# Transposing the gathered tokens of a mixture-of-experts layer by DMA instead of on TensorE, with a fourth PSUM bank for the middle layer

## The diff under test

TensorE's transposes of the gathered tokens, and the copies of them by ScalarE and VectorE, are taken out in all 15 blocks. SyncE issues a transposing DMA per group of 128 tokens, from `xg` to `xgT`, as soon as the group's gather has landed and all first-layer matmuls of the block before are done. PSUM bank 4, no longer used by the transposes, becomes the fourth bank of the first layer.

```diff
-HBANK = (0, 1, 7)
+HBANK = (0, 1, 7, 4)
...
-            def gather_flips(b, j):
-                n = 2 * NG * b + j
-                g, part = divmod(j, 2)
-                if n >= 2:
-                    (pe.wait_ge(a_xg, n // 2) if part == 0 else pe.wait_ge(v_xg, n // 2))
-                for k in range(KC):
-                    i = pe.transpose(ph[4 + part][:, k * 128:(k + 1) * 128],
-                                     xg[:, g, part * D + k * 128:part * D + (k + 1) * 128], idb[:, :])
-                i.then_inc(p_xg, 1)
...
-                if n >= 3:
-                    pe.wait_ge(a_hh, n - 2)
+                if n >= 4:
+                    pe.wait_ge(a_hh, n - 3)
...
-                        mm = pe.matmul(pb[HBANK[n % 3]][:, :].shape_from_register(live), w[:, s, cols],
+                        mm = pe.matmul(pb[HBANK[n % 4]][:, :].shape_from_register(live), w[:, s, cols],
...
             pe.wait_ge(v_map, 1)
-            for g in range(NG):
-                pe.wait_ge(d_xg[g], 16)
-                gather_flips(0, 2 * g)
-                gather_flips(0, 2 * g + 1)
...
                         if u == 0:
-                            pe.wait_ge(a_xg, NG * (b + 1))
-                            pe.wait_ge(v_xg, NG * (b + 1))
+                            pe.wait_ge(d_gT, 16 * NG * (b + 1))
...
-                    if b + 1 < NB and 20 <= u < 20 + 2 * NG:
-                        if u % 2 == 0:
-                            pe.wait_ge(d_xg[(u - 20) // 2], 16 * (b + 2))
-                        gather_flips(b + 1, u - 20)
...
-            def xg_evac(b, g):
-                act.wait_ge(p_xg, 2 * (NG * b + g) + 1)
-                act.activation(xgT[:, 0, :, g * 128:(g + 1) * 128],
-                               ph[4].rearrange("p (k t) -> p k t", k=KC), AF.Copy).then_inc(a_xg, 1)
...
-                dve.tensor_copy(xgT[:, 1, :, g * 128:(g + 1) * 128],
-                                ph[5].rearrange("p (k t) -> p k t", k=KC)).then_inc(v_xg, 1)
...
             def tokens(b):
                 gp.wait_ge(d_tb, 16 * NG * (b + 1))
                 if b:
-                    gp.wait_ge(p_xg, 2 * NG * b)
+                    gp.wait_ge(d_gT, 16 * NG * b)
...
+            gT = xgT[:, :, :, :].rearrange("p a k t -> p (a k) t")
+            for b in range(NB):
+                if b:
+                    sp.wait_ge(p_h, HC * b)
+                for g in range(NG):
+                    sp.wait_ge(d_xg[g], 16 * (b + 1))
+                    sp.dma_start(out=gT[:, :, g * 128:(g + 1) * 128], in_=xg[:, g, :],
+                                 transpose=True).then_inc(d_gT, 16)
```

More of the change, by code:

```diff
@@ L164, in build_program @@
     a_fh, v_fl = sem("a_fh"), sem("v_fl")
-    p_xg, a_xg, v_xg = sem("p_xg"), sem("a_xg"), sem("v_xg")
+    d_gT = sem("d_gT")
     p_h, a_g, a_hh, v_hl = sem("p_h"), sem("a_g"), sem("a_hh"), sem("v_hl")
@@ L634, in gelu @@
                     act.wait_ge(v_hl, n - 1)
-                act.activation(hst[:, n % 2, :], pb[HBANK[n % 3]][:, :], AF.Gelu,
+                act.activation(hst[:, n % 2, :], pb[HBANK[n % 4]][:, :], AF.Gelu,
                                bias=bb[:, b % 2, m:m + 1]).then_inc(a_g, 1)
@@ L638, in gelu @@
                     unit_done(act, b * NU - 1)
-                act.activation(hh[:, m, :], pb[HBANK[n % 3]][:, :], AF.Gelu,
+                act.activation(hh[:, m, :], pb[HBANK[n % 4]][:, :], AF.Gelu,
                                bias=bb[:, b % 2, m:m + 1]).then_inc(a_hh, 1)
@@ L651, in _ @@
             hi(1)
-            for g in range(NG):
-                xg_evac(0, g)
             for q in range(NQ):
@@ L666, in _ @@
                     y_evac(b, (u - 18) // 2)
-                if b + 1 < NB and 21 <= u < 21 + 2 * NG and u % 2:
-                    xg_evac(b + 1, (u - 21) // 2)
             y_evac(NB - 1, KC - 1)
@@ L956, in lo @@
                 dve.tensor_sub(wl[:, q % NSPL, :], stg[:, q % NSTG, :], wh[:, q % NSPL, :]).then_inc(v_fl, 1)
-            def xg_evac(b, g):
-                dve.wait_ge(p_xg, 2 * (NG * b + g) + 2)
-                dve.tensor_copy(xgT[:, 1, :, g * 128:(g + 1) * 128],
-                                ph[5].rearrange("p (k t) -> p k t", k=KC)).then_inc(v_xg, 1)
             def h_lo(b, m):
@@ L989, in _ @@
                     ys(b, (u - 19) // 2)
-                if b + 1 < NB and 22 <= u < 22 + 2 * NG and u % 2 == 0:
-                    xg_evac(b + 1, (u - 22) // 2)
             ys(NB - 1, KC - 1)
```

## The computation

```python
def ffn(x, Wr, W1, b1, W2, b2):            # DIM 1024, H 4096, E 8, K 2
    x_flat = x.reshape(-1, 1024)
    w, ind = jax.lax.top_k(x_flat @ Wr, 2)
    w = jax.nn.softmax(w, axis=-1)
    combine = jnp.einsum('tke,tk->te', jax.nn.one_hot(ind, 8), w)
    def body(acc, params):
        W1e, b1e, W2e, b2e, ce = params
        h = jax.nn.gelu(x_flat @ W1e + b1e, approximate=False)
        y = h @ W2e + b2e
        return (acc + ce[:, None] * y, None)
    out, _ = jax.lax.scan(body, jnp.zeros_like(x_flat), (W1, b1, W2, b2, combine.T))
    return out

x = x + attention(layernorm(x), Wq, Wk, Wv, Wo)
x = x + ffn(layernorm(x), Wr, W1, b1, W2, b2)
```

## Baseline

| what | before |
|---|---|
| time, 3 runs | 4220.49 us median (4205.93 to 4893.77) |
| the profiled execution: its own time | 4205.07 us |
| its span on the slowest core (core 2) | 4203.3 us |
| spans of the 8 cores | 4185.3 to 4203.3 us, granted clock 0.987 to 0.989 |
| PE busy | 4056.3 us (97%) |
| DVE, ACT, POOL busy | 2168.0 (52%), 2037.0 (48%), 898.2 us (21%) |
| DMA moved | 627.24 MB, mean 149 GB/s; weights' queue 567.55 MB, 40.9% of 16 engines |
| chain that ended last | PE 87%; L449 32%, L432 27%, L407 1%; DMA stg<-w,wix 2% |

### Profiler output for the unedited kernel

One profiled execution on the slowest core, in us unless ns is written; L12 is line 12 of the kernel. 1 busy time (PEld: TensorE's weight loads), 2 busy tenths in 40 slices (PEclk: granted clock), 3 DMA queues, 4 the chain that ended last, 5 costly groups with the idle time before them and its releaser, 6 DMA issues.

```text
span 4203.3 us, 75489 instructions; the slowest of 8 cores (4185.3 to 4203.3 us)
## 1 busy us (share of the span) xinstructions
PE 4056.3 (97%) x32835; PEld 3062.0 (73%) x32975; DVE 2168.0 (52%) x2814; ACT 2037.0 (48%) x2201; POOL 898.2 (21%) x712
## 2 busy tenths in 40 slices
PE   6999999999994999999999999999999999999997
PEld 3444555555552888888988888888884458989886
DVE  5333455445544645555565555655553325565563
ACT  4333233333322746566575664756554326566572
POOL 0000000000002314234242342423412103243221
PEclk9999999999996999999999999999999999999999
DMA  5110000000003557566675665757664326575663
GB/s 184 46 46 26 16 31 31 21 31 26 31 26 97 199 178 232 168 244 212 218 237 168 251 210 212 235 168 252 203 219 149 113 100 206 188 250 188 235 210 111
DMA packets 106025, 627.24 MB, mean 149 GB/s; under 512 B 13472, under 2 KB 15328, under 8 KB 44256
## 3 DMA queue, kind: packets, MB, share of 16 engines
q0 software_dynamic: 89856, 567.55, 40.9%
q1 hardware_dynamic: 15840, 54.84, 3.9%
HBM read 569.65 MB, written 52.72 MB: 148 GB/s over the span
## 4 chain that ended last, share of the span: by engine, by line
PE 87%; DVE 4%; issue 3%; DMA 3%; POOL 2%; ACT 2%; SPq 0%; DVEq 0%; ACTq 0%; POOLq 0%
PE pb L449 32%; PE pb L432 27%; PE pb L192 20%; DMA stg<-w,wix 2%; PE pb L198 1%; PE pb L407 1%; PE pb L244 1%; PE pb L461 1%; PE pb L236 1%; PE pb L221 1%; PE pb L247 1%; POOL stg L1025 1%; POOL xg L1017 1%; ACT L502 0%; POOL y L1034 0%
## 5 line engine op out<-in xcount | busy, mean ns | idle before, releaser
L956 DVE TENSOR_TENSOR wl<-stg,wh 128x2048 bf16<-128x2048 f32 x480 | 1098.4, 2293 | 778.6 <-ACT wh L623 753.3
L432 PE MATMUL pb<-xgT,wh 128*128 128x0 bf16 x7680 | 1340.2, 281 | 17.8 <-ACT hh L639 14.3
L432 PE MATMUL pb<-xgT,wl 128*128 128x0 bf16 x3840 | 1077.2, 281 | 0.0
L449 PE MATMUL pb<-hh,wh 128*128 128x0 bf16 x3840 | 1073.8, 280 | 0.0
L449 PE MATMUL pb<-hl,wh 128*128 128x0 bf16 x3840 | 1073.8, 280 | 0.0
L449 PE MATMUL pb<-hh,wl 128*128 128x0 bf16 x3840 | 1073.8, 280 | 0.0
L623 ACT ACTIVATE wh<-stg 128x2048 bf16<-128x2048 f32 x480 | 913.9, 1907 | 249.7 <-PE pb L449 166.8
L1025 POOL DMA_INDIRECT stg<-w,wix x480 | 561.1, 1169 | 1761.9 <-DVE wl L956 1641.5
L432 PEld LDWEIGHTS pb<-xgT,wh 128*128 128x128 bf16 x7680 | 753.4, 98 | 164.9 <-ACT hh L639 15.9
L192 PE MATMUL pb<-wkv,xT 128*128 128x512 bf16 x2241 | 501.9, 381 | 9.2 <-DVE xT L710 4.1
L635 ACT ACTIVATE hst<-pb,bb 128x512 f32<-128x512 f32 x480 | 330.1, 688 | 324.0 <-PE pb L432 323.0
(11 more groups left out here) (184 smaller groups left out, 2942.1 us busy)
## 6 DMA issues: line engine op xcount, KB each, us to landing
xr<-x_all SPq DMA_DIRECT2D x32, 512.0 KB, 4.5
wqo<-wqkvo SPq DMA_DIRECT2D x16, 512.0 KB, 15.1
y<-xr SPq DMA_DIRECT2D x16, 512.0 KB, 2.6
xn<-x2hl SPq DMA_DIRECT2D x16, 512.0 KB, 3.4
stg<-w,wix POOLq DMA_INDIRECT x480
x2hl<-wqkvo SPq DMA_DIRECT2D x8, 512.0 KB, 3.7
x2T<-wqkvo SPq DMA_DIRECT2D x8, 512.0 KB, 3.6
xn<-am SPq DMA_DIRECT2D x4, 512.0 KB, 18.1
```

The lines of the kernel that those rows point to most:

```text
L432: mm = pe.matmul(pb[HBANK[n % 3]][:, :].shape_from_register(live), w[:, s, cols], xgT[:, a, k, :].shape_from_register(live), start=(k == 0 ...
L449: mm = pe.matmul(pb[2 + j % 2][:, :].shape_from_register(live), w[:, s, cols], src[:, 16 * half + i, :].shape_from_register(live), start=( ...
L956: dve.tensor_sub(wl[:, q % NSPL, :], stg[:, q % NSTG, :], wh[:, q % NSPL, :]).then_inc(v_fl, 1)
```

## Measured

New time over old: 1.049, so slower.

The changed kernel takes 4468.24 us (median of 4 runs, 4393.97 to 4518.42) against 4213.48 us before: a ratio of 1.049, 95% interval 1.035 to 1.063. It is slower. In some executions of either kernel the cores of one die show a lower granted clock and take longer, and the ratio is taken without them. The profiled execution took 4393.97 us, the one before 4205.07 us.

What follows compares the result with a forecast made beforehand. It took TensorE to bound the kernel behind the first block. From about 4210 us it took off 49 and 8 us and added 25 less 7 for the first block: some 4170 us, predicted as 4168 us, range 4135 to 4330.

Steps and rivals of the forecast that it cites:

- What bounds the kernel: Behind the first FFN block: TensorE, matmuls back to back at full clock; middle layer's one sizeable wait is 17.8 us.
- the saving: Later blocks: 49 us from 112 sets of transposes at 0.44 us, plus 8 us of waits for hh through the fourth bank.
- So they are hidden: Later blocks: four transposing DMAs of 5 to 8 us each fit in about 98 us before the next block needs them.
- strongest rival: Transposing DMAs at 32 us each: fourteen blocks wait 30 us each, the first 121 more, 4690 us; slower by over 2%: 0.25.
- The first block: Before the first matmul nothing hides the transposing DMAs: 20 to 30 us replace 6.9 us.

## Looking back

### Why the prediction was wrong

**What bounds the kernel** (TensorE, back to back) was right for the kernel before, and so was the saving. It was put at 49 us for the transposes and 8 us for the waits in front of the first layer's matmuls. With the transposing DMAs left out of the 14 later blocks, core 4 started its first block 28.8 us later than before and still ended 27.8 us sooner: 56.7 us saved, where 57 had been put. The matmuls' waits for ScalarE's `hh` (11.4 us on core 4 before) were gone, and 5.8 us of waits for split weights stood in their place, so these waits gave back some 6 us and not 8. That the fourth bank alone did it isn't shown, as ScalarE was also rid of its copies in every such run.

**"So they are hidden" is the step that failed.** The prediction priced a transposing DMA of 512 KB at 5 to 8 us, from a plain store of 512 KB that lands in 3.4 us, let four of them run beside 98 us of second layer, and put nothing for them into the sum behind the first block. They did land in time: on no core does TensorE wait for the transposed tokens after the first block. But the price was that of quiet engines. With the transposes one at a time, one took 4.3 us with nothing beside, 6.7 us (median) with at most one load of weights in flight, and 30.3 us beside three in the first block of core 4, and the loads became late with them: beside the transposes of the changed kernel's first block they landed after 21.4 us (median) instead of 6.3 us. The second layer uses up a 1 MB load every 5.3 us and has five staging buffers. TensorE ran dry and waited 196 us instead of 12 us on core 4; some 40 us more went to matmuls at the lower granted clock after the waits. These 184 and 40 us are the term that the sum had at nothing. The prediction asked whether the transposes would be in time for the next block, and left what they would do to the weights' loads to half a sentence at its strongest rival.

**The first block** was mis-sized by little: 20 to 30 us were expected in place of 6.9 us, and it was 35 us on core 4 (21 to 39 us over the cores). With no loads of weights beside the transposes it was 15.7 us.

**The strongest rival** (a transposing DMA many times dearer than a plain one, four taking 128 us) had the right kind of cause and the wrong way to the end: it priced a wait for the transposed tokens, which in the changed kernel occurs only at the first block. The path runs through the weights. (Its terms add up to 4694 us, where it says 4690.)

**The main cause**, as the runs leave it, is that transposing DMAs and the weights' loads in flight together slow each other. With the transposing DMAs left out of the later blocks the kernel took 4182 us instead of 4394 us. Plain copies of the same bytes at the same moments took 4165 us in 4 KB runs and 4159 us in 256-byte runs, so neither bytes nor the count of small packets is the cost (19 ns a packet as plain copies, 81 ns transposing, both beside the weights). Transposes one at a time still took 4369 us, so several in flight are not the main part of it; with the weights' loads held back in the first block, four at once cost 22 ns a packet.

The price goes with the number of loads beside. Where the transposes went one at a time, they landed after 6.7 us (median) with at most one load of weights in flight at their issue, 12.8 us with two, 28.9 us with three or more, over 120 transposes on two cores. A load that was issued with two others in flight landed after 8.5 us without a transpose and 20.6 us with one. That is an order found within one run and not set by an edit. It fits the run with the four transposes spread over the layer, 4276 us: where a packet cost 24 ns, 20 loads of 6.9 us in 100 us make 1.4 in flight (an estimate), and on another core a packet came to 95 ns. Lateness would then feed itself, since late loads leave more of them in flight at once; that last step is my reading, and no run isolates it.

The Trainium skill, Advanced Engine Details and Errata, section X-Bar Transpose (TRN2), says that transposing DMAs on this chip are as fast as regular ones and expects 350 to 400 GB/s. With no load of weights beside, the first half comes near: 22 ns a packet against 19 ns for plain ones of the same size. Beside the weights' loads of the changed kernel it doesn't hold (81 ns against 19 ns). The rate isn't reached in any run here, from issue to landing: 0.52 MB in 4.3 us is 122 GB/s with nothing beside, 0.52 MB in 30.3 us is 17 GB/s beside loads, and 2.1 MB in 15.7 us is 134 GB/s for four at once. The measurement decides.

**What stays open** is where in the DMA path the two meet, and whether it is the transposing itself or its writing across partitions, which the plain copies didn't do. The number of loads isn't all: one at a time, the first transpose beside the first block's three loads took 30.3 us on core 4 and 13.7 us on core 0. Nor was it tried whether the loads of other cores count.

### What to carry to other kernels

Price a DMA by what it does to the transfers that run beside it, not only by its own time: work moved off a bound engine onto "idle" DMA engines (here 60% busy) can starve the stream that feeds the bound engine. By these runs a transposing DMA belongs where at most one bulk load is in flight; beside this stream of 1 MB loads, TensorE's transposes at 0.44 us for a set of eight were the cheap way. When a small transfer looks guilty, first replace it by a plain copy of the same bytes in the same runs: that tells the bytes and the packets apart from the kind of operation.

### What the runs showed of the hardware that was not expected

- A transposing DMA of 512 KB from SBUF to SBUF takes 4.3 us alone and 13.7 to 30.3 us beside three loads of 1 MB each (first block, one at a time, cores 0 and 4). Its 2080 packets of 252 bytes (mean) cost 22 ns each with no load beside and 24 ns with one or two in flight, near the 19 ns of plain 256-byte runs, and 81 to 95 ns in the bad case.
- The slowing is mutual: beside four transposing DMAs the 1 MB loads landed after 21.4 us (median, up to 42.5) against 6.3 us.
- Short waits cost clock. After waits of 4.3 and 6.0 us the next 96 matmuls took 12.28 and 12.61 us instead of 10.56 us, with a granted clock of 0.50 (1.2 GHz) at their start. Over the blocks of core 4 that made 84.5 us of work at 0.50 in place of 6.6 us.
